# Routing a top-2 mixture of experts in one row space with fixed regions per expert, in four rounds, with 71 tiles in place of 78

### What does this kernel compute?

```python
x = x + attn(layernorm(x), k, v)                    # bank, exact gelu
x = x + xattn(layernorm(x), ctx, ctx, Wq, ..., bv)  # softmax over 77 rows
# the part that the change touches, on hidden = layernorm(x)
h = rms_weight * hidden * rsqrt(mean(hidden**2) + 1e-6)
scores = softmax(h @ gate_w.T)                      # 8 experts
top_w, top_i = top_k(scores, 2); top_w /= sum(top_w)
out = sum over the 2 chosen experts e of top_w[e] * (silu(h @ w1[e].T) * (h @ w3[e].T)) @ w2[e].T
x = x + hidden + out
```

### What was edited?

All rounds share one `hrows`, in which every expert has a fixed region of 33 blocks of 128 rows, and a `carry` of rows per expert runs on from round to round. There are four rounds of two groups (8 token tiles, 16 sends each). Rounds 0 and 1 are routed at iterations 4 and 6 of the group loop, rounds 2 and 3 beside the tiles. The list of tiles (expert and block of each) is made in three stages: 25 tiles that are full after groups 0 to 3 whatever the counts, 16 more after groups 4 and 5, and the last 30, of which those left over read null blocks. The rows past each expert's last are written once, from a zeroed buffer, in place of the fill of all of `hrows`. A row is now 130 words (128 features, target, weight); it is prepared in two copies, one per choice, so the target is not bumped between sends. The weight, from a tanh in place of exp and a reciprocal, is multiplied in by `gated_rows`, and the end only adds. A ring of 11 rows tiles takes the loads, in the space of `xT_s`. The results of groups 0 to 5 are combined by GpSimd beside the last tiles, those of groups 6 and 7 by VectorE after them (before: 0 to 3 and 5 by GpSimd, 4, 6 and 7 by VectorE). The loops are written out.

The diff, cut:

```diff
-HALVES = 2
+ROUNDS = 4
+HB = 4
+RING = 11
...
+    ROUTED_GROUPS = (4, 6, 8)
+    LEAST = [2 * g * GT - (E - 1) for g in ROUTED_GROUPS[:2]]
+    MOST = 2 * NT + E - 1
+    COUNTS = (LEAST[0], LEAST[1] - LEAST[0], MOST - LEAST[1])
+    STARTS = (0, LEAST[0], LEAST[1])
+    TILES = MOST
+    EARLY = 2 * ROUTED_GROUPS[1] * GT + E - 1
...
+        hrow = xT_s[:, :, :].rearrange("p u c -> p (u c)")[:, 0:RING * R].rearrange("p (u r) -> p u r", r=R)
...
-        ROUTE = HG + 2
+        ROUTE = {4: 0, 6: 1}
+        COMBINE = EARLY + LAG + 3
... SyncE
-                if g <= HALVES * FU:
-                    fill(*divmod(g - 1, FU))
+            def load(n):
+                u = n % RING
+                if n >= RING:
+                    m = n - RING
+                    sp.wait_ge(y_free[m % FU], 16 * (m // FU + 1))
+                reg = row_reg[n % 4]
+                sp.reg_load(reg, tile_at[0:1, n:n + 1])
+                sp.dma_start(hrow[:, u, :], blocks[...]).then_inc(hrow_in[u], 16)
+            sp.wait_ge(s["x1T_ready"], NG)
+            sp.wait_ge(s["stage_ready"], 1)
+            for r in range(2):
+                sp.wait_ge(sent[r], 16 * 2 * RT)
+            for n in range(TILES):
+                if n == STARTS[1]:
+                    sp.wait_ge(s["stage_ready"], 2)
+                    sp.wait_ge(sent[2], 16 * 2 * RT)
+                if n == STARTS[2]:
+                    sp.wait_ge(sent[3], 16 * 2 * RT)
+                    sp.wait_ge(s["nulls_in"], 16)
+                    sp.wait_ge(s["pads_in"], 16 * E)
+                load(n)
... TensorE
+            places = {..., 6: [(route, 2)], 7: [(router_rows, last)], 11: [(router_logits, last)], 20: [(route, 3)]}
... VectorE
-                V.tensor_tensor(act_s[:, u, :], silu[:], sbank[1][:, 0:I], ALU.mult).then_inc(s["act_ready"], 1)
+                V.scalar_tensor_tensor(out=act_s[:, n % FU, :], in0=silu[:], scalar=hrow[:, n % RING, D + 1:D + 2], in1=sbank[1][:, 0:I],
+                                       op0=ALU.mult, op1=ALU.mult).then_inc(s["act_ready"], 1)
-                V.tensor_copy(target[:, bass.ds(n, 1)], hrow[:, u, D:R].bitcast(I32))
...
+                    if step is norm2 and i in ROUTE:
+                        choose_first(ROUTE[i])
+                        choose_second(ROUTE[i])
+                    if step is add_attn and i in ROUTE:
+                        copy_counts(ROUTE[i])
+                        next_rows(ROUTE[i])
+                        rows_of(ROUTE[i])
+                    if step is shift and i in ROUTE:
+                        mix_weights(ROUTE[i])
+                if i == 6:
+                    stage_parts(0); stage_owner(0); stage_rows(0); stage_taken(0)
...
+            for g in range(ROUTED_GROUPS[1], NG):
+                dve.wait_ge(y_in[g], 16)
+                link(V.tensor_tensor(xa[:, tl, :], xa[:, tl, :], got(g)[:, :, 0, :], ALU.add))
+                V.tensor_tensor(xa[:, tl, :], xa[:, tl, :], got(g)[:, :, 1, :], ALU.add).then_inc(combined[g], 1)
... GpSimd
-            SENDS = ((0, 4, 11), (4, 0, 9))
+            SENDS = {4: (0, 0, 0, 5), 5: (4, 3, 3, 1), 6: (0, 0, 0, 5), 7: (4, 3, 3, 1)}
...
+                if 7 <= n < 7 + 16:
+                    send(rows[2], 1)
+                if 17 <= n < 17 + 16:
+                    send(rows[3], 1)
+                if 0 <= n - COMBINE < 2 * ROUTED_GROUPS[1]:
+                    combine(*divmod(n - COMBINE, 2))
-                if n >= ROUTED:
-                    send(rows_1, 1 + (n % 4 == 0))
```

More of the change, by code:

```diff
@@ L56, in decoder_kernel @@
     NI = I // IC
[L57 to L68, removed]
+    RT = NT // ROUNDS
+    RG = NG // ROUNDS
+    BLOCKS = (NT * P) // P + 1
+    ROUTED_GROUPS = (4, 6, 8)
[5 more added lines that the diff above has]
+    EARLY = 2 * ROUTED_GROUPS[1] * GT + E - 1
+    NULLS = E - 1
+    assert S == P and D == P and E == NG and NI * IC == I and GT * RG == RT
+    R = D + 2
+    YT = 2 * NT * P
+    hrows = nc.dram_tensor("hrows", ((E * BLOCKS + NULLS) * P, R), F32, kind="Internal").ap()
+    yrows = nc.dram_tensor("yrows", (YT + (E + NULLS) * P, D), F32, kind="Internal").ap()
     with ExitStack() as ctx:
@@ L136, in decoder_kernel @@
         z_scale, z_shift = sb("z_scale", [P, GT]), sb("z_shift", [P, GT])
-        RE = [P, HT, E]
-        top = [sb(f"top{k}", [P, HT]) for k in range(2)]
-        first = sb("first", [P, HT])
+        RE = [P, RT, E]
+        top = [sb(f"top{k}", [P, RT]) for k in range(2)]
+        first = sb("first", [P, RT])
         eq, cand = sb("eq", RE), sb("cand", RE)
@@ L206, in decoder_kernel, with beside, act_bank @@
         FIRST, LAST = -1, NG
-        ROUTE = HG + 2
+        ROUTE = {4: 0, 6: 1}
+        SPLITS = ((0,), (1, 2), (3, 4), (5,), (6,), (7,))
         def splits(i):
[L211 to L216, removed]
+            return SPLITS[i] if 0 <= i < len(SPLITS) else ()
         last, prev = NG - 1, NG - 2
-        assert JOINT % FU == 0 and JOINT % 2 == 1 and LAG == FU
+        assert LAG == FU
         def there(n):
[L222 to L247, removed]
+            return 0 <= n < TILES
+        def beside(places, place):
+            for step, g in places.get(place, ()):
+                step(g)
+        def act_bank(n):
+            return (tbank, vbank)[n % 2] if n < JOINT - 1 else (tbank, vbank, abank)[n % FU]
         def logit_columns(g):
@@ L330, in store @@
[L330 to L362, removed]
@@ L363, in _ @@
-            store(0)
-            results(1, range(HG, NG))
-            store(1)
+            blocks = hrows.rearrange("(b p) r -> b p r", p=P)
+            row_reg = [sp.alloc_register(f"row{u}") for u in range(4)]
+            def load(n):
[5 more added lines that the diff above has]
+                sp.reg_load(reg, tile_at[0:1, n:n + 1])
+                sp.dma_start(hrow[:, u, :], blocks[bass.ds(sp.snap(reg, min_val=0, max_val=E * BLOCKS + NULLS - 1), 1), :, :]
+                             .rearrange("o p r -> p (o r)")).then_inc(hrow_in[u], 16)
@@ new lines, in results, with store, tiles_stored @@
+            def results(g):
+                sp.dma_start(got(g), yrows[0:YT, :].rearrange("(p t k) d -> p t k d", t=NT, k=2)[:, g * GT:(g + 1) * GT, :, :]).then_inc(y_in[g], 16)
+            def store(g):
+                sp.wait_ge(combined[g], 1)
+                sp.dma_start(out[g * GT:(g + 1) * GT].rearrange("b t d -> t b d"),
+                             xa[:, g * GT:(g + 1) * GT, :]).then_inc(s["stored"], 16)
+            def tiles_stored(end):
+                for u in range(FU):
+                    sp.wait_ge(y_free[u], 16 * len(range(u, end, FU)))
@@ new lines, in _ @@
+            sp.wait_ge(s["x1T_ready"], NG)
[11 more added lines that the diff above has]
+                load(n)
+                if n == NULLS_AT:
+                    write_nulls()
+                if n == PADS_AT:
+                    write_pads()
+                if n == EARLY + RING:
+                    tiles_stored(EARLY)
+                if EARLY + RING <= n < EARLY + RING + HB:
+                    results(n - EARLY - RING)
@@ L366, in _ @@
+            for g in range(HB, ROUTED_GROUPS[1]):
+                sp.wait_ge(combined[g - HB], 1)
+                results(g)
+            for g in range(ROUTED_GROUPS[1] - HB):
+                store(g)
+            for g in range(ROUTED_GROUPS[1] - HB, ROUTED_GROUPS[1]):
+                store(g)
+            tiles_stored(TILES)
+            for g in range(ROUTED_GROUPS[1], NG):
+                results(g)
+            for g in range(ROUTED_GROUPS[1], NG):
+                store(g)
             sp.wait_ge(s["stored"], 16 * NG)
@@ L444, in attn_scores @@
             def attn_scores(g):
-                if g == ROUTE - 1:
-                    pe.wait_ge(s["counts_copied"], 1)
+                wait(pe, s["counts_copied"], {3: 1, 5: 2}.get(g, 0))
                 pe.wait_ge(s["m_ready"], g + 1)
@@ L473, in router_logits @@
             def router_logits(g):
+                wait(pe, s["counts_copied"], 3 if g == last else 0)
                 wait(pe, s["lg_copied"], g)
@@ L531, in iteration @@
                         fold()
+                    if c == 4 and i in ROUTE:
+                        route(ROUTE[i])
                     for step, d in steps[c]:
@@ L536, in iteration @@
                         bank_values(i, c - 1)
-                    if c == 3 and i == ROUTE:
-                        route(0)
                 if on(i):
@@ L573, in turn_and_down @@
                 if there(m):
-                    v = (u - 1) % FU
-                    bank = act_bank(m, v)
                     pe.wait_ge(s["act_ready"], m + 1)
-                    wait(pe, s["aT_ready"], m - (1 if isinstance(m, int) and m < JOINT - 1 else FU - 1))
-                    if isinstance(m, int) and m == 1:
+                    wait(pe, s["aT_ready"], m - (1 if m < JOINT - 1 else FU - 1))
+                    if m == 1:
                         pe.wait_ge(s["x2T_ready"], NG)
@@ L624, in _ @@
```

(169 more changed lines are left out.)

388 lines of the change are left out of this document (181 added, 207 removed).

### What did one profiled run look like?

How to read it: one execution, slowest core, us unless ns; L and a number is a source line. 1 busy time by engine, 2 the same in 40 slices (tenths; PEclk the granted TensorE clock), 3 DMA queues, 4 the chain that set the end, 5 groups by cost and what they waited for, 6 DMA issues and landing times.

```text
span 467.3 us, 8968 instructions
## 1 busy us (share of the span) xinstructions
PE 392.4 (84%) x2322; PEld 320.1 (68%) x2323; DVE 267.7 (57%) x863; ACT 234.1 (50%) x513; POOL 219.7 (47%) x222
## 2 busy tenths in 40 slices
PE   4499899999998959733969999999999999999800
PEld 3465566777675636432858899888899999999700
DVE  0312136363446542323488887766787878788645
ACT  1355667867765554423442455544555555555400
POOL 1033435424241086871032777677643478873431
PEclk9689989999998999885787999999999999999955
DMA  8710717852522011111010222222213341113152
GB/s 253 218 30 31 170 59 170 179 153 66 112 54 35 12 48 46 39 46 35 13 30 29 81 75 81 66 77 76 70 50 95 96 145 46 56 49 116 51 191 90
DMA packets 44025, 38.99 MB, mean 83 GB/s; under 512 B 5248, under 2 KB 37888, under 8 KB 44000
## 3 DMA queue, kind: packets, MB, share of 16 engines
q1 hardware_dynamic: 39456, 29.34, 24.1%
q0 software_dynamic: 4544, 9.35, 5.5%
HBM read 22.08 MB, written 16.59 MB: 83 GB/s over the span
## 4 chain that ended last, share of the span: by engine, by line
PE 49%; POOL 21%; issue 8%; DVE 8%; DMA 8%; ACT 2%; SPq 1%; DVEq 0%; POOLq 0%; ACTq 0%
PE s L381 19%; POOL hrows L1181 13%; PE o_acc L398 7%; POOL yrows L1221 5%; PE gb L588 5%; DMA xT_s<-xT 4%; PE gb L590 2%; DVE xa L1082 2%; PE ab L585 2%; PE tb L585 2%; DMA hrows<-hk,pos 1%; PE vb L585 1%; PE gb L407 1%; POOL scales L1120 1%; PE o_acc L561 1%
## 5 line engine op out<-in xcount | busy, mean ns | idle before, releaser
L1221 POOL DMA_INDIRECT yrows<-ysb,target x78 | 75.5, 968 | 87.8 <-DVE ysb L1041 78.9
L588 PE MATMUL gb<-w,turned_hi 112*128 x312 | 99.7, 366 | 1.4 <-DVE ysb L1041 1.4
L1181 POOL DMA_INDIRECT hrows<-hk,pos x64 | 61.9, 968 | 32.6 <-issue 31.7
L381 PE MATMUL s<-w_hi,hT_hi 128*128 x156 | 69.8, 447 | 1.2 <-DVE hT_lo L1029 1.2
L398 PE MATMUL o_acc<-shared,vN_s 128*128 128x512 f32 x128 | 69.9, 639 | 0.1
L590 PE MATMUL gb<-w,turned_lo 112*128 x312 | 69.9, 224 | 0.0
L639 ACT ACTIVATE shared<-s 128x512 f32<-128x512 f32 x64 | 37.8, 597 | 58.9 <-PE s L381 58.8
L588 PEld LDWEIGHTS gb<-w,turned_hi 112*128 112x128 f32 x312 | 62.6, 201 | 6.6 <-issue 1.9
L590 PEld LDWEIGHTS gb<-w,turned_lo 112*128 112x128 f32 x312 | 60.6, 194 | 0.0
L381 PE MATMUL s<-w_hi,hT_lo 128*128 x156 | 58.4, 375 | 0.0
L381 PE MATMUL s<-w_lo,hT_hi 128*128 x156 | 58.1, 373 | 0.0
(11 more groups left out here) (177 smaller groups left out, 822.9 us busy)
## 6 DMA issues: line engine op xcount, KB each, us to landing
hrows<-silu SPq DMA_DIRECT2D x6, 838.5 KB, 7.8
hrow<-hrows SPq DMA_DIRECT2D x78, 64.5 KB
hk<-yrows SPq DMA_DIRECT2D x8, 512.0 KB, 4.1
w_raw<-w13T SPq DMA_DIRECT2D x8, 448.0 KB, 3.7
xT_s<-xT SPq DMA_DIRECT2D x8, 256.0 KB, 6.7
out<-xa SPq DMA_DIRECT2D x8, 256.0 KB, 2.4
w_raw<-w2T SPq DMA_DIRECT2D x8, 224.0 KB, 4.3
yrows<-ysb,target POOLq DMA_INDIRECT x78, 2.2
```

The source lines that it names most:

```text
L381: mm = nc.tensor.matmul(dst, left[a], right[b], start=(k == 0), stop=(k == 2))
L588: nc.tensor.matmul(gbank[:, 0:2 * P], aT_hi[:, u, c, :], w2_2[:, bass.ds(at_c, 2 * P)], start=(c == 0), stop=False)
L1181: G.indirect_dma_start(hrows[h], bass.IndirectOffsetOnAxis(pos[k][:, t:t + 1], 0), hk_rows[:, t, :], None).then_inc(scattered[h][k], 16)
L1221: G.indirect_dma_start(yrows[m // FT], bass.IndirectOffsetOnAxis(target[:, m:m + 1], 0), ysb[:, m % FU, :], None).then_inc(y_free[m % FU], 16)
```

### How long did it take before?

| | |
|---|---|
| median of 3 runs | 467.34 us (466.36 to 469.07) |
| profiled execution, its own time | 469.15 us |
| its span in the profile | 467.3 us |
| busy: TensorE, VectorE, ScalarE, GpSimd | 392.4, 267.7, 234.1, 219.7 us |
| mean granted TensorE clock | 0.919 of full |
| indirect sends into hrows: 64, GpSimd time of one | 968 ns |
| indirect scatters into yrows: 78, GpSimd time of one | 968 ns |
| VectorE ysb (end of a tile's work): first and last start | 233.6 and 444.5 us |

### Faster or slower?

The kernel now needs 7.5% less time.

The change makes the kernel faster: 431.54 us (median of 4 runs, 431.01 to 433.58) against 466.85 us in the same session, a ratio of 0.9246 with a 95% interval of 0.92 to 0.9293. The profiled execution took 431.84 us, with a span of 430.1 us against 467.3.

What follows compares the result with a forecast made beforehand. From about 330 us on TensorE was taken to set the pace, with waits for sends before the tiles. 467.3 - 17.9 (tiles) - 11 (sends, clock) - 8.5 (end) - 1 (fill) + 6 (new losses) = 434.9 us; predicted 435 us, range 426 to 447.

Steps and rivals of the forecast that it cites:

- Seven tiles at 2.56 us, 17.9 us: Tile stage: TensorE sets the pace, a tile ends every 2.56 us, so seven tiles fewer save 17.9 us.
- TensorE would wait 8 us less for the sends and be spared 3 us of low clock: 11 us: Between attention and tiles: half the sends leave two iterations earlier, saving 8 us of idle time and 3 us at low clock.
- The end would be 8.5 us shorter: After the last tile: four plain adds replace VectorE's 24 weighted ones, 7.5 us off, plus 1 us for fewer groups to load.
- The attention stage would come out even: Attention stage: the fill's disappearance gives perhaps 1 us; sends inside iteration 5 cost 1 us.
- The tile stage would keep its loss of 0.2 us a tile beside sends, and lose another 5 us: Tiles beside sends stay at 2.78 us against 2.56; tile 25's wait costs 2 us, small VectorE instructions and clock dips 3 us.
- The way to slower: First 35 tiles: GpSimd's sends and loads held at tiles 25 and 41 stall TensorE to 1.2 GHz, about 472 us; slower: 0.02.

Runs made afterwards that it cites:

- the unchanged kernel: The kernel after the change with no further edit, timed again in the second session of follow-up runs: 432.54 us (431.77 to 433.28), ratio 0.922 to the kernel before.

### Why the total was right, and which steps were not

**The main cause.** The kernel is 35.3 us faster (431.54 against 466.85 us) mainly because it multiplies 71 tiles in place of 78, each 2.6 us of TensorE's time: with 78 tiles the changed kernel takes 18.7 us longer by the profiled executions, 18.3 us of it between the first and the last tile's sum. Three more reasons each have a run of their own. The sends that the first tile needs end earlier: with 16 spare sends ahead of the last 16 real ones, so that these end nearly as late as before, it takes 9.5 us (by the ratios to the kernel before) to 12.3 us (by medians) longer, some 4 us of it from GpSimd being busier a stage earlier. The end combines less: with the old division of the combining it takes 6.6 us longer. And `hrows` is no longer filled with zeros: with the fill put back into the changed kernel its profile is 9 us behind at the values product of attention group 2 (of 0 to 7), and its time 3.5 us (by ratios) to 6.8 us (by medians) up. The single values needn't add up: each also carries the clock and the transfers of its run, and against them stands a new loss of 7.5 us at the tile that waits for round 2.

**Seven tiles at 2.56 us, 17.9 us: right.** The late tiles of both kernels end every 2.56 to 2.58 us, and 7 added ones cost 2.6 us each.

**TensorE would wait 8 us less for the sends and be spared 3 us of low clock: 11 us, right in mechanism, near in size.** The last of these sends was expected to land near 200 us and goes out at 186.44 us, so the wait for the first rows went from 10.75 us to nothing, 10.9 us by the landmarks; but of the low clock next to nothing came back. The next wait, 4.4 us for the last group's probs, ends 7 us after the first row is turned, and TensorE runs at 1.2 GHz (granted 0.50) from 200 to 210 us as it did before from 210 to 225 us: up to the first tile's sum it works 10.2 us at that clock, before 9.9 us. By the first tile's sum 9.0 us are left. In a second profile of the changed kernel it works only 7.1 us at the low clock, and first row to first sum takes 20.6 us in place of 22.0 us, so this part varies by over 1 us. The Trainium skill says, in "TensorE: Matmul & The Clock Gate", section "What's actually happening", "the default state is throttled, and activity releases the throttle": the trace agrees, for the granted clock fell to 0.50 at 198.4 us, when TensorE had worked 1.0 us since 195.0 us, and rose again at 212.0 us, after it had been busy from 201.8 us on.

**The end would be 8.5 us shorter: 9.9 us.** VectorE's part shrank by 7.8 us (10.49 to 2.7 us) where 7.5 were forecast; the loads and stores gave 2.1 us where 1 was. Not all of it is the new division of the combining: with the old one put back the end grew by 6.6 us, and the other 3.4 us came with the rest of the change (VectorE's 24 adds took 10.5 us before and 8.8 us there).

**The attention stage would come out even (1 us for the fill, 1 us against for sends inside an earlier iteration): the step that failed most.** It became 7.9 us shorter. The transfers of xT beside the fill landed in 8.4 us (median of three) before and in 4.0 us after; TensorE's waits of 2.24 and 0.71 us for them vanished and 3.4 us were gained by the values product of group 1. They were TensorE's largest waits from 44 to 90 us in the trace before, for a load with no other reason to be late, and the forecast passed over them. Another 3.7 us came between the values products of groups 4 and 5 (from 135.83 to 160.87 us before, from 132.84 to 154.20 after), where the kernel before routed 16 token tiles with waits of 1.88 us for x1T and 0.87 us for the counts; the kernel after routes 8, and had no wait over 0.9 us there. The add that makes x1T stood on VectorE behind 1.9 us of small routing instructions:

```profile
144.55 0.29 DVE L902 TENSOR_TENSOR hot<-cand,first 128x128 f32<-128x128 f32 x1
144.88 0.69 DVE L822 TENSOR_TENSOR x1T<-xT_s,o_acc 128x512 f32<-128x512 f32 x1
145.71 0.92 PE L422 MATMUL ab<-ident,x1T 128*128 128x128 f32 x4 [1.88 <-DVE x1T L822]
```

The last transfer of the fill also fell there (137.3 to 144.2 us), but it isn't the cause: with the fill put back this stretch took 21.4 us (142.10 to 163.47 us), as in the unchanged kernel, against 25.0 us before. That the routing is the cause is read from the traces only; no run has isolated it. The last 1.2 us, between groups 6 and 7 (14.7 us before, 13.5 us after), stay unexplained.

**The tile stage would keep its loss of 0.2 us a tile beside sends, and lose another 5 us (2 us at tile 25, 3 us for small instructions and the clock): right in the sum's direction, too low in size, and with a wrong cause.** The stage shrank by 10.4 us from its first to its last sum, 7.5 us short of 17.9. The tile that waits for round 2 held TensorE for 4.2 us and dropped its clock; its distance and the next are 7.5 us longer than with round 2 sent earlier, in place of 2. The steps with three indirect issues were not slowed by them: VectorE had waited 11.8 us for scatters before and did not wait at all after, and with one issue fewer in these steps the same distances of 4.2 and 2.1 us stayed. By the timeline they come from the table of the last 30 tiles, about 2 us of small VectorE instructions in every second step; no run has moved these. GpSimd's issues do become the limit, with VectorE waiting 2.4 us for one scatter, once they are moved closer together. Sending round 2 earlier brought the kernel to 428.98 us, 3.6 us below 432.54.

**The way to slower** (loads and sends stalling TensorE so often that much of the first 35 tiles runs at 1.2 GHz, 472 us) did not come: over 255 to 330 us the granted clock was 0.95, with one dip of 6.8 us at tile 25.

The sum, 434.9 us, was near in part by luck: an unforeseen gain of 7.9 us in the attention stage and 1.4 us more at the end than forecast stood against 2.5 us less gained in the tile stage and 2 us less at its start.

### What carries over to other kernels?

A wait of the limiting engine for a load is to be asked what else moves bytes just then: a bulk transfer whose result nobody needs yet (here a fill of six times 838 KB) can lengthen the loads that somebody does wait for. Where work is cut into rounds, the gate is the last send of the round that the next tile needs, so its sends go first wherever the issuing engine has idle time. And a program of small instructions on an engine that also serves each tile is better cut into pieces that fit into its slack of one tile, here about 0.3 us, than laid down 2 us at a time.

### What did the runs show of the hardware?

- An indirect transfer of 128 rows keeps GpSimd for 0.96 to 0.97 us (medians) and the next starts 1.27 us after it, at 520 bytes a row as at 516, and lands 2.2 to 2.3 us after it is issued. The Trainium skill has, in "DMA: Bandwidth & Descriptors", section "Anatomy of one DMA — SWDGE (gpsimd) path", a fixed part of about 2.0 us and one that grows with the bytes, bytes / 436e3 us; 64 KB come to an estimate of 2.15 us by it: the trace agrees, with 2.2 us for the scatters before and 2.3 us after.
- The unchanged kernel stayed within 431.0 to 433.6 us over 8 runs, while the kernel before ranged from 469.1 to 475.3 us in one session and the changed kernel with the fill from 438.3 to 442.4. That the fill makes the time less steady isn't shown, as the runs without it that had 78 tiles, early sends or the old end also ranged over 4 to 5 us.
